# A two-block transformer kernel, one core: the next layer's first two attention units run inside the last network group, and the first network group is normalised between draining attention steps

## The chip, the cores and the metric

The kernel runs on one core of a Trainium2 chip. The metric is device time in microseconds (us) from the first to the last instruction, as the median of several runs. The engines of the core are TensorE (PE; its weight loads are shown as PEld), VectorE (DVE), ScalarE (ACT), GpSimd (POOL) and SyncE (SP), which issues all the DMAs here. Each works through its own instruction stream in order and waits on semaphores for the others.

## The reference

The input is 16 sequences of 256 tokens of width 128. Two modulated blocks follow each other; each is an attention part and a feed-forward part, with layer norms, shifts, scales and gates. The change lies in the feed-forward part of block 0, which is itself a small transformer of DEPTH = 6 layers, with 16 heads of 64 and windows of 32 tokens:

```python
for i in range(DEPTH):
    x = attn_layer(shift_tokens(x), Wqkv[i], q_scale[i], k_scale[i], Wo[i]) + x
    x = ffn_layer(shift_tokens(x), ln_g[i], ln_b[i], W1[i], b1[i], W2[i], b2[i]) + x
```

`shift_tokens` moves half of the features one token down within a sequence. `attn_layer` projects to queries, keys and values, normalises queries and keys per head, rotates them, attends within a window and the one before it, and projects back. `ffn_layer` is a layer norm, a product with W1 whose second half goes through an exact gelu and multiplies the first, and a product with W2.

## The kernel before

`local_layers` holds the six layers. On each engine they are one hardware loop, `Fori(0, DEPTH)`, whose body is a layer; a branch at its end goes back to its start. The residual stream `yT` stays in on-chip memory, features on partitions.

Attention is cut into 64 **units** per layer (`UPL`): 16 sequences times `UPS` = 4, where a unit is 128 tokens of one sequence by 8 heads. Units are software-pipelined by `slot(u)`: slot n runs the projections of unit n (lag 0), the normalisation factors of unit n-1 (lag 1), transposes, scores and softmax of n-2, the values' product of n-3, the transposes of n-4 and the output projection of n-5. So the first slots of a layer hold little work (`was(lag)` is false) and the last five (`Slot(layer, k, NB)`, k = 0 to 4, `has(0)` false) only drain. Slots 0 to 7 and those after the loop are written out; slots 8 on run in an inner loop of four.

In slot n, PE projects keys into PSUM bank `PJ[1]` and queries into `PJ[0]`, ACT squares both (`squares`), DVE multiplies them by the rotary tables (`rotate`, three multiplies each), sums the squares, and in the next slot makes `rn` by a Newton step from ACT's Ln and Exp; POOL adds the halves and multiplies by `rn`. When the queries are rotated, PE projects the values into `PJ[0]`, ACT copies them to `vt`, and SP issues 8 or 10 DMAs of `vt` to `vv` in window order, which unit n's product reads in slot n+3. `vt` has four places, so before ACT writes unit n's values it waits for the DMAs of unit n-4 and, when n is the first or second unit of a sequence, of unit n-2 too, which also read that place.

The network part runs over `NGRP` = 8 **groups** of 512 tokens. A group is turned (`turn`: transposes and layer-norm statistics on DVE, the power on POOL), normalised (`norm`), scaled and shifted into `xnT` and split into a high and a low part (`split`, ACT then DVE), and multiplied (`multiply`: three `chunk`s of 3 + 3 matmuls, three `down`s, ACT `gelu`, DVE `gated`, and DVE `close`, which adds the result to `yT`). The groups use the same PSUM banks as the units: `NA`, `NX`, `Y` = `PJ[1]`, `PJ[0]`, `TA`. The first group is woven into the five draining slots. ACT loads the gelu table after slot 1 of the drain and the Ln/Exp table at the layer's end.

SP waits for the last `close` before it issues the 13 DMAs of the next layer's network weights (`gated_weights_load`), and only then those of unit 0's values. The shifted input of sequence 0 (`shifted_sequence_load`) and the projection weights are already there when the last group starts.

## Time and profile before

| what | value |
|---|---|
| median of 3 runs | 4199.61 us (4196.9 to 4211.38) |
| profiled execution, its own time | 4213.03 us |
| its span, first to last instruction | 4211.2 us |
| busy share of the span: PE, DVE, ACT, POOL | 90%, 76%, 68%, 52% |
| mean granted TensorE clock | 0.948 of 2.4 GHz |

The busy shares are means over stages that differ much. The kernel's other phases are the same in both versions, so what matters is the time at two places of each layer: the drain with the first group, and the passage from one layer's last group to the next layer's first units.

### The profile page before, as it was taken

To read this page: it belongs to the slowest core of one execution; us is meant where nothing else is said; L and a number is where in the kernel's file an instruction comes from. 1 tells how busy PE (TensorE), PEld (TensorE's weight loads), DVE (VectorE), ACT (ScalarE), POOL (GpSimd) and SP (SyncE) were. 2 spreads that over 40 slices of the span, in tenths; PEclk is the share of its full clock that TensorE was granted. 3 is DMA by queue.
4 is the path that set the end of the run, shared out by engine and by line. 5 is a ranking of instruction groups with operands and counts; after the bars stand their busy time and mean duration, and the time that the engine had idled before them with its cause. 6 is when DMAs were issued, how large, how long until landed. Compare 5 with 4: busy or idle time off the path is not lost. (4 is left out here: it accounts for less than half of the span.)

```text
span 4211.2 us, 185670 instructions
## 1 busy us (share of the span) xinstructions
PE 3795.9 (90%) x68782; PEld 2987.9 (71%) x68782; DVE 3201.1 (76%) x9882; ACT 2875.0 (68%) x8531; POOL 2183.3 (52%) x2250
## 2 busy tenths in 40 slices
PE   4656999989999899998899998999989999599997
PEld 3333788857888578886788866888668886377774
DVE  4645788867888678886788867888768887588883
ACT  2223788847888468885688856888568885388883
POOL 1212677736777367773677736777457774300000
PEclk7777999999999999999999998999999999799998
DMA  1001233322333223332233322333223332100000
GB/s 38 1 5 37 73 80 79 80 57 74 79 79 80 56 73 79 79 81 59 71 79 80 79 60 71 79 80 79 64 69 78 79 79 68 33 0 0 0 0 25
DMA packets 306983, 248.72 MB, mean 59 GB/s; under 512 B 74873, under 2 KB 301400, under 8 KB 305880
## 3 DMA queue, kind: packets, MB, share of 16 engines
q1 hardware_dynamic: 306776, 246.02, 23.1%
q8 instruction: 123, 2.02, 0.2%
q14 instruction: 84, 0.69, 0.1%
HBM read 26.70 MB, written 2.12 MB: 7 GB/s over the span
## 5 line engine op out<-in xcount | busy, mean ns | idle before, releaser
L733 ACT ACTIVATE wa_pb<-wa_sc,wa_nm 128x64 f32<-128x64 f32 x3072 | 670.2, 329 | 412.0 <-DVE wa_nm L921 412.0
L1051 POOL TENSOR_TENSOR wa_t<-wa_t,wa_rn 128x512 f32<-128x512 f32 x768 | 785.2, 1043 | 276.2 <-DVE wa_rn L914 270.0
L1057 POOL TENSOR_TENSOR wa_t<-wa_t 128x512 f32<-128x512 f32 x384 | 495.2, 1290 | 550.4 <-DVE wa_t L886 550.3
L884 DVE TENSOR_TENSOR wa_t<-wa_pj,wa_ctab 128x512 f32<-128x512 f32 x768 | 526.2, 685 | 283.0 <-PE wa_ta L537 215.1
L44 PE MATMUL wa_pj<-lw_wqkv_high,wa_xhigh 128*128 128x512 f32 x1152 | 543.9, 472 | 97.7 <-issue 42.6
L742 ACT ACTIVATE wa_sq<-wa_pj 128x512 f32<-128x512 f32 x768 | 488.6, 638 | 151.9 <-PE wa_pj L46 151.7
L1066 POOL TENSOR_TENSOR wa_t<-wa_t 128x512 f32<-128x512 f32 x384 | 490.8, 1278 | 0.0
L46 PE MATMUL wa_pj<-lw_wqkv_high,wa_xlow 128*128 128x512 f32 x1152 | 470.5, 408 | 0.9 <-issue 0.7
L45 PE MATMUL wa_pj<-lw_wqkv_low,wa_xhigh 128*128 128x512 f32 x1152 | 468.0, 406 | 0.0
L930 DVE TENSOR_REDUCE wa_raw<-wa_sq 128x16 f32<-128x1024 f32 x384 | 449.0, 1169 | 0.0
L599 PE MATMUL wa_ob<-wa_oT,wa_wo 128*128 128x128 f32 x3072 | 408.9, 276 | 0.8 <-DVE wa_on L935 0.2
L646 PE MATMUL wa_ob<-wa_vv,wa_pT 64*32 64x65 f32 x24576 | 366.9, 228 | 33.8 <-issue 33.8
L599 PEld LDWEIGHTS wa_ob<-wa_oT,wa_wo 128*128 128x128 f32 x3072 | 376.9, 193 | 2.7 <-issue 2.1
L44 PEld LDWEIGHTS wa_pj<-lw_wqkv_high,wa_xhigh 128*128 128x128 f32 x1152 | 221.9, 193 | 178.4 <-issue 61.3
L636 PE MATMUL wa_sc<-wa_kT,wa_qT 64*32 64x64 f32 x24576 | 338.5, 224 | 0.0
L921 DVE TENSOR_REDUCE wa_nm<-wa_sc 128x8 f32<-128x512 f32 x384 | 265.5, 691 | 90.1 <-PE wa_sc L636 88.3
L646 PEld LDWEIGHTS wa_ob<-wa_vv,wa_pT 64*32 64x32 f32 x24576 | 300.7, 105 | 39.5 <-issue 37.5
L227 POOL TENSOR_TENSOR n_rstd<-n_mv,eps 128x4 f32<-128x4 f32 x32 | 6.4, 201 | 604.1 <-DVE n_mv L210 604.1
L885 DVE TENSOR_TENSOR wa_t<-wa_pj,wa_stab 128x256 f32<-128x256 f32 x768 | 316.8, 413 | 0.0
L886 DVE TENSOR_TENSOR wa_t<-wa_pj,wa_stab 128x256 f32<-128x256 f32 x768 | 316.6, 412 | 0.0
L636 PEld LDWEIGHTS wa_sc<-wa_kT,wa_qT 64*32 64x32 f32 x24576 | 275.9, 105 | 46.5
L46 PEld LDWEIGHTS wa_pj<-lw_wqkv_high,wa_xlow 128*128 128x128 f32 x1152 | 225.5, 196 | 53.8
(260 smaller groups left out, 8741.4 us busy)
## 6 DMA issues: line engine op xcount, KB each, us to landing
wa_vv<-wa_vt SPq DMA_DIRECT2D x2304, 65.0 KB, 2.0
wa_vv<-wa_vt SPq DMA_DIRECT2D x1152, 32.5 KB, 1.9
lw_wqkv<-L_ffn_Wqkv SPq DMA_DIRECT2D x7, 1536.0 KB
lw_xs<-yT SPq DMA_DIRECT2D x97, 64.0 KB, 1.9
lw_xs<-yT SPq DMA_DIRECT2D x97, 63.8 KB, 2.0
lw_fs<-yT SPq DMA_DIRECT2D x48, 128.0 KB
lw_fs<-yT SPq DMA_DIRECT2D x96, 63.8 KB
wa_wo<-L_ffn_Wo SPq DMA_DIRECT2D x7, 512.0 KB, 3.7
```

The lines of the kernel that those rows point to most:

```text
L44: nc.tensor.matmul(out, lhs[0], rhs[0], start=start, stop=False)
L45: nc.tensor.matmul(out, lhs[0], rhs[1], start=False, stop=False)
L46: return nc.tensor.matmul(out, lhs[1], rhs[0], start=False, stop=stop)
L599: last = nc.tensor.matmul(OB[:, 0, Y0:Y0 + 128], wo[:, PR * h + j, :], oT[:, u.tile(5), PR * h + j, :], start=(j == 0), stop=(j == PR - 1) ...
L636: last = nc.tensor.matmul(SC[q, e, p * KEYS:(p + 1) * KEYS], qT[r, u.par(2), p, q], kT[r, h2, p, k0:k0 + KEYS], start=False, stop=True, sk ...
L646: last = nc.tensor.matmul(OB[q, e, p * VW:(p + 1) * VW], pT[r, u.par(3), p, q], vv[r, u.ring(3), n, p, :], start=True, stop=True, skip_gro ...
L733: last = nc.scalar.activation(pb[:, u.par(2), p, e, :], SC[:, e, p * KEYS:(p + 1) * KEYS], ACT.Exp, bias=nm[:, u.par(2), e, p:p + 1])
L742: nc.scalar.activation(sq[:, j * HG:(j + 1) * HG, :], PJ[j][:, :].rearrange("p (h d) -> p h d", h=HG), ACT.Square).then_inc(s.sq_done, 1)
L884: nc.vector.tensor_tensor(t1[:, b, j], x, table(ctab, slice(0, HD)), ALU.mult)
L1051: nc.gpsimd.tensor_tensor(here, here, rn[:, u.par(1), j * HG:(j + 1) * HG].unsqueeze(2).broadcast_to((128, HG, HD)), ALU.mult).then_inc(s. ...
L1057: nc.gpsimd.tensor_tensor(t1[:, b, 0], t1[:, b, 0], t2[:, b, 0], ALU.add).then_inc(s.qadd_done, 1)
L1066: nc.gpsimd.tensor_tensor(t1[:, b, 1], t1[:, b, 1], t2[:, b, 1], ALU.add).then_inc(s.kadd_done, 1)
```

## The change

Three edits, in `local_layers`.

1. Slots 0 and 1 of each layer leave the loop body's start. For layer 0 they stand once ahead of the loop; for every other layer they run in the layer before, in a new function `closing`, which takes the place of `multiply` for the last group. `Slot(..., ahead=1)` counts semaphores as the next layer does. PE mixes the two units' nine-pass projections between the group's chunks, ACT its squares and value copies between the gelus, DVE its rotations and sums between `gated` and `close`; POOL does both slots after its last weight split; SP issues the value DMAs of both units before it branches back to the network weights. After the last layer the two units are also computed, and nothing uses them; SP then waits for their DMAs. The three slots 5 behind, which would need them, don't run.
2. In the drain, `norm(first)` on DVE stands inside slot 1 of the drain, after its addition to `yT`, instead of behind that slot.
3. The first group's scale and shift (`scale_shift`) is a DVE tensor_scalar instead of ACT's Identity, ACT's part of `split` stands directly behind slot 1, and the gelu table is loaded after slot 2 instead of ahead of `norm`.

```diff
         slot(Slot(layer, k, 0))
     for k in range(UPS):
         slot(Slot(layer, k, 1))
@@ -388,7 +389,7 @@
             slot(Slot(layer, k, NB - 1))
 
 
...
@@ -398,7 +399,7 @@
     with eng.Fori(0, NGRP - 3) as loop:
         multiply(LayerGroup(layer, 1, loop), step(turn, 3, loop), step(norm, 2, loop), step(split, 2, loop))
     multiply(LayerGroup(layer, NGRP - 2), nothing, step(norm, NGRP - 1), step(split, NGRP - 1))
-    multiply(LayerGroup(layer, NGRP - 1), nothing, nothing, nothing)
+    closing(LayerGroup(layer, NGRP - 1), Slot(layer, 0, 0, ahead=1), Slot(layer, 1, 0, ahead=1))
 
...
                         shifted_group_load(sp, g, lw, LayerGroup(u.layer, 0), s.fs_ready)
 
+                slot(Slot(0, 0, 0))
+                slot(Slot(0, 1, 0))
...
                     sp.wait_ge(s.y_out, layer * NGRP + 1)
@@ -527,8 +531,13 @@
 
                     sp.wait_ge(s.y_out, layer * NGRP + 2)
                     shifted_sequence_load(sp, g, lw, 0, s.xs_ready)
+                    slot(Slot(layer, 0, 0, ahead=1))
+                    slot(Slot(layer, 1, 0, ahead=1))
 
                 sp.wait_ge(s.w_o, DEPTH * 16 + 16)
+                sp.wait_ge(s.v_ready0, DEPTH * (VDMA[0] * NB) + VDMA[0])
+                sp.wait_ge(s.v_ready1, DEPTH * (VDMA[1] * NB) + VDMA[1])
+                sp.wait_ge(s.xs_ready, DEPTH * (32 * NB) + 64)
 
             @block.tensor
             def _(pe):
...
+                def keys_queries(u):
+                    if u.k == 0:
+                        pe.wait_ge(s.split_done, u.sequence(4, u.lead, 2))
+                    if u.k == 2:
+                        pe.wait_ge(s.split_done, u.sequence(4, u.lead, 4))
+                    if u.was(1):
+                        pe.wait_ge(s.rot_done, u.count(2, 1, 2))
+                    else:
+                        pe.wait_ge(s.w_low, u.layer * WPARTS + (WPARTS * u.ahead + WPARTS))
+                    project(u, PJ[1], 1)
+                    if u.was(1):
+                        pe.wait_ge(s.v_out, u.count(1, 1, 1))
+                    project(u, PJ[0], 0)
+
+                def values(u):
+                    pe.wait_ge(s.rot_done, u.count(2, 0, 1))
+                    project(u, PJ[0], 2)
...
+                def closing(u, one, two):
+                    pe.wait_ge(s.xn_parts, u.n(1, 1))
+                    chunk(u, 0)
+                    keys_queries(one)
+                    chunk(u, 1)
+                    down(u, 0)
+                    values(one)
+                    chunk(u, 2)
+                    keys_queries(two)
+                    down(u, 1)
+                    down(u, 2)
+                    values(two)
+
+                slot(Slot(0, 0, 0))
+                slot(Slot(0, 1, 0))
 
                 with pe.Fori(0, DEPTH) as layer:
                     units(pe, layer, slot, NB - 2)
@@ -719,13 +749,31 @@
                     chunk(first, 2)
                     down(first, 1)
                     down(first, 2)
-                    groups(pe, layer, multiply, turn, norm)
+                    groups(pe, layer, multiply, closing, turn, norm)
 
...
@@ -823,23 +853,34 @@
                     gelu(u, 2)
                     split_next()
 
+                def closing(u, one, two):
+                    gelu(u, 0)
+                    squares(one, 0)
+                    squares(one, 1)
+                    gelu(u, 1)
+                    values(one)
+                    gelu(u, 2)
+                    nc.scalar.preload_act_table_set("natural_log_exp_and_others")
+                    slot(two)
+
+                slot(Slot(0, 0, 0))
+                slot(Slot(0, 1, 0))
+
                 with act.Fori(0, DEPTH) as layer:
                     units(act, layer, slot, NB - 2)
                     first = LayerGroup(layer, 0)
                     slot(Slot(layer, 0, NB))
                     slot(Slot(layer, 1, NB))
-                    nc.scalar.preload_act_table_set("gelu_and_others")
-                    norm(first)
                     split(first)
                     slot(Slot(layer, 2, NB))
+                    nc.scalar.preload_act_table_set("gelu_and_others")
                     gelu(first, 0)
                     slot(Slot(layer, 3, NB))
                     gelu(first, 1)
                     norm(LayerGroup(layer, 1))
                     gelu(first, 2)
                     split(LayerGroup(layer, 1))
-                    groups(act, layer, multiply, None, norm, split)
-                    nc.scalar.preload_act_table_set("natural_log_exp_and_others")
+                    groups(act, layer, multiply, closing, None, norm, split)
 
             @block.vector
             def _(dve):
...
+                def slot(u, between=None):
                     if u.has(0):
-                        dve.wait_ge(s.sq_done, u.count(2, 0, 1))
...
                         col = slice(c0, c0 + 128) if u.loop is None else bass.ds(u.loop * SEQ + c0, 128)
                         nc.vector.tensor_tensor(yT[:, col], OB[:, 0, Y0:Y0 + 128], yT[:, col], ALU.add).then_inc(s.wo_out, 1)
+                    if between:
+                        between()
                     if u.has(0):
-                        dve.wait_ge(s.sq_done, u.count(2, 0, 2))
-                        if u.was(2):
...
@@ -965,6 +1013,13 @@
                                                        rstd[:, t:t + 1], ALU.subtract, ALU.mult)
                     last.then_inc(s.normed, 1)
 
+                def scale_shift(u):
+
+                    dve.wait_ge(s.gated_loaded, u.layer * (16 * GATED_LOADS) + 16 * GATED_LOADS)
+                    dve.wait_ge(s.xn_turned, u.n(1, 1))
+                    nc.vector.tensor_scalar(xnT[:, :], NX[:, :], vec[:, 0:1], vec[:, 1:2], ALU.mult,
+                                            ALU.add).then_inc(s.xn_out, 1)
+
                 def split(u):
 
                     dve.wait_ge(s.xn_out, u.n(2, 2))
...
+                def closing(u, one, two):
+                    gated(u, 0)
+                    rotate(one, 0)
+                    rotate(one, 1)
+                    gated(u, 1)
+                    sums(one)
+                    clamp(one)
+                    gated(u, 2)
+                    rotate(two, 0)
+                    close(u)
+                    rotate(two, 1)
+                    newton(two)
+                    sums(two)
+                    clamp(two)
+
+                slot(Slot(0, 0, 0))
+                slot(Slot(0, 1, 0))
 
                 with dve.Fori(0, DEPTH) as layer:
                     units(dve, layer, slot, NB - 2)
                     first, second = LayerGroup(layer, 0), LayerGroup(layer, 1)
                     slot(Slot(layer, 0, NB))
                     turn(first)
-                    slot(Slot(layer, 1, NB))
-                    norm(first)
+                    slot(Slot(layer, 1, NB), lambda: norm(first))
+                    scale_shift(first)
                     split(first)
                     slot(Slot(layer, 2, NB))
                     turn(second)
@@ -1021,7 +1091,7 @@
                     gated(first, 2)
                     split(second)
                     close(first)
-                    groups(dve, layer, multiply, turn, norm, split)
+                    groups(dve, layer, multiply, closing, turn, norm, split)
 
...
+                def closing(u, one, two):
+                    split_input(0, one.sequence(32, 0, 32), one.sequence(4, 0, 1))
+                    slot(one)
+                    slot(two)
+
+                split_input(0, 32, 1)
+                slot(Slot(0, 0, 0))
+                slot(Slot(0, 1, 0))
+
                 with pool.Fori(0, DEPTH) as layer:
-                    split_input(0, layer * (32 * NB) + 32, layer * (4 * NB) + 1)
                     units(pool, layer, slot, NB - 3)
                     slot(Slot(layer, 0, NB))
                     turn(LayerGroup(layer, 0))
                     turn(LayerGroup(layer, 1))
                     turn(LayerGroup(layer, 2))
-                    groups(pool, layer, multiply, turn)
+                    groups(pool, layer, multiply, closing, turn)
```

How the instructions move on the engines, from the built programs. `wa_pj` is the projection bank (`PJ`, also the group's transposes), `gm_` names belong to the groups, `wa_sc`, `wa_tb`, `wa_ob` take the chunks' products, `wa_ta` the down product.

First place: PE at the end of the layer's body. Before, the last down matmuls are followed by the branch back:

```order
L44 MATMUL wa_sc<-gm_xhigh,lw_w_high 113x512
L45 MATMUL wa_sc<-gm_xlow,lw_w_high 113x512
L46 MATMUL wa_sc<-gm_xhigh,lw_w_low 113x512
L682 REGISTER_ALU
L685 MATMUL wa_ta<-gm_hid,lw_w 128x512
L682 REGISTER_ALU
L685 MATMUL wa_ta<-gm_hid,lw_w 128x512
L701 REGISTER_ALU
L701 COMPARE_AND_BRANCH
```

With the change, the key and query projections of the second unit, the downs, and its value projection stand ahead of that branch:

```order
L45 MATMUL wa_pj<-lw_wqkv_low,wa_xhigh 128x512
L46 MATMUL wa_pj<-lw_wqkv_high,wa_xlow 128x512
L696 REGISTER_ALU
L699 MATMUL wa_ta<-gm_hid,lw_w 128x512
L696 REGISTER_ALU
L699 MATMUL wa_ta<-gm_hid,lw_w 128x512
L572 REGISTER_ALU
L44 MATMUL wa_pj<-lw_wqkv_high,wa_xhigh 128x512
L45 MATMUL wa_pj<-lw_wqkv_low,wa_xhigh 128x512
L46 MATMUL wa_pj<-lw_wqkv_high,wa_xlow 128x512
L731 REGISTER_ALU
L731 COMPARE_AND_BRANCH
```

So the branch moved behind all of unit 1's projections. The slots' nine passes each left the start of the body for this place.

Second place: DVE at the end of the body. Before, `close` is the last that it does:

```order
L980 SCALAR_TENSOR_TENSOR gm_hid<-wa_ob,lw_b,gm_gl 114x512
L976 REGISTER_ALU
L980 SCALAR_TENSOR_TENSOR gm_hid<-wa_sc,lw_b,gm_gl 113x512
L1002 ISA
L986 SCALAR_TENSOR_TENSOR yT<-wa_ta,lw_vec,yT 128x512
L1005 REGISTER_ALU
L1005 COMPARE_AND_BRANCH
```

With the change (from the last group's third `gated` to the branch; L926 to L928 are one rotation, L945 to L952 the Newton step, L934 and L940 the sums):

```order
L923 REGISTER_ALU
L926 TENSOR_TENSOR wa_t<-wa_pj,wa_ctab 128x512
L927 TENSOR_TENSOR wa_t<-wa_pj,wa_stab 128x8x32
L928 TENSOR_TENSOR wa_t<-wa_pj,wa_stab 128x8x32
L945 TENSOR_TENSOR wa_rc<-wa_rg 128x16
L947 SCALAR_TENSOR_TENSOR wa_rc<-wa_rc,wa_ss 128x16
L952 SCALAR_TENSOR_TENSOR wa_rn<-wa_rc,wa_rg 128x16
L934 TENSOR_REDUCE wa_raw<-wa_sq 128x16
L937 REGISTER_ALU
L940 TENSOR_REDUCE wa_ss<-wa_raw 128x16
L1075 REGISTER_ALU
L1075 COMPARE_AND_BRANCH
```

Behind the group's `close` (just ahead of these rows) now stand the keys' rotation of unit 1, the Newton step of unit 0 and the sums of unit 1, and only then the branch.

Third place: ACT in the drain, from the softmax of the drain's slot 1 to the first gelu. Before:

```order
L733 ACTIVATE wa_pb<-wa_sc,wa_nm 128x64 x8
L831 ACT_TABLE_LOAD
L798 ISA
L802 ISA
L803 ACTIVATE gm_xnT<-wa_pj,lw_vec 128x512
L807 ISA
L810 ACTIVATE gm_xhigh<-gm_xnT 128x512
L763 ACTIVATE wa_pT<-wa_tb 128x512
L777 REGISTER_ALU
L778 ACTIVATE wa_oT<-wa_ta 128x512
L814 ISA
```

With the change:

```order
L781 ACTIVATE wa_pb<-wa_sc,wa_nm 128x64 x8
L837 ISA
L840 ACTIVATE gm_xhigh<-gm_xnT 128x512
L803 ACTIVATE wa_pT<-wa_tb 128x512
L817 REGISTER_ALU
L818 ACTIVATE wa_oT<-wa_ta 128x512
L876 ACT_TABLE_LOAD
L844 ISA
L846 ACTIVATE gm_gl<-wa_sc,lw_b 114x512
```

The table load moved from ahead of the group's split to behind the two copies of slot 2, and the scale and shift (L803) left ACT; on DVE the same place reads, with the change (L1012 is `norm`, L1020 `scale_shift`, L1026 `split`):

```order
L962 TENSOR_TENSOR yT<-wa_ob,yT 128x128
L1012 TENSOR_SCALAR gm_xn<-wa_pj,gm_mv,gm_rstd 128x128 x4
L973 REGISTER_ALU
L974 TENSOR_REDUCE wa_nm<-wa_sc 128x8
L979 RECIPROCAL wa_rs<-wa_ob 128x8
L986 TENSOR_TENSOR wa_on<-wa_ob,wa_rs 128x2x4x64
L1018 ISA
L1020 TENSOR_SCALAR gm_xnT<-wa_pj,lw_vec 128x512
L1025 ISA
L1026 TENSOR_TENSOR gm_xlow<-gm_xnT,gm_xhigh 128x512
L962 TENSOR_TENSOR yT<-wa_ob,yT 128x128
```

where L1012 stood behind L986 before.

## Rows read from the trace of the kernel before

**Rows 1.** The page's first line.
```profile
span 4211.2 us, 185670 instructions
```

**Rows 2.** Stretches in a layer: us, busy time by engine, clock, DMA share, GB/s.
```profile
931.40:944.00 12.60, 8.09 (x18) 4.95 (x18) 6.54 (x15) 3.30 (x8) 4.53 (x5) 0.62 0.28 68
944.00:951.60 7.60, 6.04 (x83) 4.54 (x83) 4.90 (x14) 3.58 (x8) 4.72 (x6) 0.78 0.34 85
```

**Rows 3.** The layer loops' branches, PE (all six) and DVE (one passage): ns min/median/max, starts.
```profile
L701 PEldq COMPARE_BRANCH  x6: 76/3308/3717, 927.9 to 3590.4; - x6
...
L1005 DVEq COMPARE_BRANCH  x1: 56/56/56, 929.1 to 929.1; - x1
L1005 DVEq FUSED_REGOPS  x1: 62/62/62, 932.1 to 932.1; - x1
```

**Rows 4.** Timeline at the first passage: start, us, engine, line, operation [idle before].
```profile
921.30 0.76 PE L44 MATMUL wa_sc<-gm_xhigh,lw_w_high 128*114 128x512 f32 x1
...
922.59 0.40 PE L45 MATMUL wa_sc<-gm_xlow,lw_w_high 128*114 128x512 f32 x1
...
922.83 0.40 PE L46 MATMUL wa_sc<-gm_xhigh,lw_w_low 128*114 128x512 f32 x1
...
927.77 0.30 PEld L685 LDWEIGHTS wa_ta<-gm_hid,lw_w 113*128 113x128 f32 x2 [0.88 <-DVE gm_hid L980]
...
929.00 0.75 DVE L986 SCALAR_TENSOR_TENSOR yT<-wa_ta,lw_vec,yT 128x512 f32<-128x512 f32 x1 [1.29 <-PE wa_ta L685]
...
931.42 0.29 PEld L44 LDWEIGHTS wa_pj<-lw_wqkv_high,wa_xhigh 128*128 128x128 f32 x1 [3.36 <-issue]
...
944.05 0.50 PE L44 MATMUL wa_pj<-lw_wqkv_high,wa_xhigh 128*128 128x512 f32 x1 [0.30 <-DVE wa_t L886]
...
948.28 0.69 DVE L884 TENSOR_TENSOR wa_t<-wa_pj,wa_ctab 128x512 f32<-128x512 f32 x1 [2.38 <-PE wa_ta L537]
```

**Rows 5.** The page's costliest groups: busy us, mean ns of one, idle before.
```profile
L884 DVE TENSOR_TENSOR wa_t<-wa_pj,wa_ctab 128x512 f32<-128x512 f32 x768 | 526.2, 685 | 283.0 <-PE wa_ta L537 215.1
...
L742 ACT ACTIVATE wa_sq<-wa_pj 128x512 f32<-128x512 f32 x768 | 488.6, 638 | 151.9 <-PE wa_pj L46 151.7
...
L930 DVE TENSOR_REDUCE wa_raw<-wa_sq 128x16 f32<-128x1024 f32 x384 | 449.0, 1169 | 0.0
```

**Rows 6.** Timeline of the first layer's drain.
```profile
851.43 1.02 POOL L1096 TENSOR_TENSOR gm_rstd<-gm_rstd,mhalf 128x4 f32<-128x4 f32 x1
...
855.63 1.36 DVE L964 TENSOR_SCALAR gm_xn<-wa_pj,gm_mv,gm_rstd 128x128 f32<-128x128 f32 x4
...
856.67 1.28 ACT L831 ACT_TABLE_LOAD   x1
...
857.04 0.65 PE L668 MATMUL wa_pj<-ident,gm_xn 128*128 128x128 f32 x4 [2.36 <-DVE gm_xn L964]
...
861.83 0.49 PE L44 MATMUL wa_sc<-gm_xhigh,lw_w_high 128*114 128x512 f32 x1
```

**Rows 7.** SP's issues after the passage, and the page's row of the value DMAs.
```profile
938.75 0.38 SPq L308 DMA_DIRECT2D lw_vec<-L_ffn_b  x1
939.27 1.76 SPq L491 DMA_DIRECT2D wa_vv<-wa_vt  x3
...
wa_vv<-wa_vt SPq DMA_DIRECT2D x2304, 65.0 KB, 2.0
```

**Rows 8.** ACT's copies to `vt` in slots 2 and 4, and slot 4's softmax.
```profile
950.71 0.60 ACT L788 ACTIVATE wa_vt<-wa_pj 128x512 f32<-128x512 f32 x1 [1.06 <-PE wa_pj L46]
...
964.22 0.60 ACT L788 ACTIVATE wa_vt<-wa_pj 128x512 f32<-128x512 f32 x1
...
965.92 1.75 ACT L733 ACTIVATE wa_pb<-wa_sc,wa_nm 128x64 f32<-128x64 f32 x8 [1.10 <-DVE wa_nm L921]
```

**Rows 9.** PE's weight loads in slot 5.
```profile
973.81 0.38 PEld L646 LDWEIGHTS wa_ob<-wa_vv,wa_pT 64*32 64x32 f32 x34 [1.86 <-issue]
```

**Rows 10.** The next phase's first work after the last layer.
```profile
3593.67 1.56 DVE L2046 SCALAR_TENSOR_TENSOR xT<-yT,mod,xT  x3 [1.43 <-PEq L59]
```

More of the change, by code:

```diff
@@ L323, with __init__ @@
 class Slot:
-    def __init__(self, layer, k, lead, loop=None):
+    def __init__(self, layer, k, lead, loop=None, ahead=0):
         self.layer, self.k, self.lead, self.loop, self.tail = layer, k, lead, loop, lead == NB
+        self.ahead = ahead
     def was(self, lag):
@@ L338, in count @@
     def count(self, per, lag, r):
-        here = self.layer * (UPL * per) + (per * (UPS * self.lead + self.k - lag) + r)
+        here = self.layer * (UPL * per) + (per * (UPL * self.ahead + UPS * self.lead + self.k - lag) + r)
         return here if self.loop is None else here + self.loop * (UPS * per)
     def sequence(self, per, seq, r):
-        here = self.layer * (per * NB) + (per * seq + r)
+        here = self.layer * (per * NB) + (per * (NB * self.ahead + seq) + r)
         return here if self.loop is None else here + self.loop * per
@@ L377, in units @@
 def units(eng, layer, slot, looped):
-    for k in range(UPS):
+    for k in range(2, UPS):
         slot(Slot(layer, k, 0))
@@ L388, in units, with groups @@
             slot(Slot(layer, k, NB - 1))
-def groups(eng, layer, multiply, turn=None, norm=None, split=None):
+def groups(eng, layer, multiply, closing, turn=None, norm=None, split=None):
     def step(f, *at):
@@ L561, in slot @@
                     if u.has(0):
[L562 to L573 removed]
+                        keys_queries(u)
                     if u.has(2):
@@ L618, in slot @@
                     if u.has(0):
-                        pe.wait_ge(s.rot_done, u.count(2, 0, 1))
-                        project(PJ[0], 2).then_inc(s.proj_done, 1)
+                        values(u)
                     if u.has(2):
@@ L757, in slot @@
                     if u.has(0):
-                        squares(1)
+                        squares(u, 1)
                     if u.has(3):
@@ L781, in slot @@
                     if u.has(0):
[L783 to L789 removed]
+                        values(u)
                     if u.has(2):
@@ L798, in norm @@
                     act.wait_ge(s.xn_turned, u.n(1, 1))
-                    if u.has(1):
-                        act.wait_ge(s.xn_parts, u.n(1, 1, 1))
-                    else:
-                        act.wait_ge(s.gated_loaded, u.layer * (16 * GATED_LOADS) + 16 * GATED_LOADS)
+                    act.wait_ge(s.xn_parts, u.n(1, 1, 1))
                     nc.scalar.activation(xnT[:, :], NX[:, :], ACT.Identity, bias=vec[:, 1:2],
```

122 lines of the change are left out of this document (57 added, 65 removed).

## The prediction

> **What bounds the kernel now.** I read the page first, for the span [rows 1] and for which engine is busiest, then the timeline of one layer's end and the next one's start, then the drain, and last what each engine's loop branch costs. PE is the busiest, but the change touches two places of a layer where PE stands still, so its mean share says nothing here.
>
> The first place is the passage between layers [rows 4]. PE starts the last group's first chunk at 921.30, loads the last down weight at 927.77 and then nothing until 931.42. DVE's `close` runs from 929.00 to 929.75. Unit 0's projections begin at 931.42, unit 2's only at 944.05. In these 12.6 us PE works 8.1, at a granted clock of 0.62, and DVE 6.5 [rows 2]: 18 passes, with the chain project, square, rotate, project values, copy exposed twice, because slots 0 and 1 have nothing else in them. What lets slot 2 run is the next row to look at: unit 2's rotation starts at 948.28, when PE has transposed unit 0's queries.
>
> The second place is the drain [rows 6]. The first group's power is done at 852.45, but DVE normalises at 855.63, behind slot 1's softmax work; PE's transposes follow at 857.04 after 2.36 us of idleness, ACT loads its table from 856.67, and the first chunk starts at 861.83.
>
> The passage occurs five times, the drain six times; the branch row has six executions, one per layer [rows 3]. The rest of a layer is not touched.
>
> **The drain's edits.** Times are those of the first layer. `norm(first)` needs the power (852.45) and DVE, free then, so it runs from about 852.5 to 853.9. PE's transposes come when slot 1's products are issued, at 854.7, where PE's idle time before the row at 857.04 begins. The scale and shift on DVE is one operation of 128 x 512 out of PSUM; no row before has it. The nearest are L884 at 0.685 and `close` at 0.75 [rows 4, 5]; I take 0.7, behind DVE's slot 1 work, so it ends at about 856.4. ACT's softmax of slot 1 ends at 856.65 (the table load follows at once), so its half of the split starts there instead of after load, scale and shift, 0.63 or so for each half, and DVE's ends at about 858.0. Slot 2's chain (copy of the weights, addition to yT, transposes, values' product) now starts 2.0 to 2.1 sooner, since PE's idle stretch and ACT's load are gone from ahead of it, so chunk 0 starts at about 859.8 instead of 861.83. The table load is not gone, it stands ahead of the first gelu: copies of slot 2 end at about 859.75, the load at 861.05, the chunk's gate is ready at 860.8. So the gelu waits 0.3, and nothing reads its result for several us. I take 2.05 a layer, six times: **-12.3**. Bounds: 1.0, if DVE's extra operation shifts slot 2, and the 2.36 of PE's idle.
>
> That load is the first place for a rule. The row shows 1.28 us and the next ACT operation starts with the load's end: 856.67 to 857.95, scale and shift right behind [rows 6]. The Trainium skill (ScalarE: Activation LUTs, What ACT_TABLE_LOAD costs) counts 2.66 us per switch, a drain included. By that figure the load ahead of `slot(two)` in the last group would hold unit 1's squares some 1.3 us, 8 us over six layers, and the sum below would be about -31. The trace has no such drain on either side of the load, so I keep 1.28.
>
> **The last group with two units in it.** A pass costs 0.23 to 0.24 at full clock (922.59 to 922.83) [rows 4], a square 0.64, a rotation about 1.3 (0.685 and two of half the width), the sum 1.17 [rows 5], a down about 0.9 (estimate, from 927.77 to the 929.00 at which the last one's result is read). In PE's order: chunk 0 to 923.1, keys and queries of unit 0 to 924.5, chunk 1 to 925.9, down 0 to 926.7. Unit 0's queries are out at 924.6, squared at 925.3, rotated at 926.6, so its values project from 926.7 to 927.4 with no wait. Chunk 2 to 928.8, keys and queries of unit 1 to 930.2, downs 1 and 2 to 931.9 (their `gated` is done at 928.5 and 930.6, since DVE now does rotations and a sum in between). Unit 1's queries are squared at 931.0, behind ACT's load (928.95 to 930.2), rotated at 932.25, and its values project until 932.8. Group and two units so take PE 11.5 us in place of 6.6 for the group alone. DVE goes on: `close` to 933.0, keys' rotation to 934.3, Newton step to 934.9, sums to 936.3. POOL has unit 0's keys normalised at 936.0 and its queries at 937.0.
>
> **The branch.** PE needs 3.3 us for the branch at the body's end (median of six) and DVE 3.0 (929.1 to 932.1) [rows 3]. Before, DVE's lies under PE's; both are paid once. With the change they are still there, and DVE's comes out into the open: DVE is done at 936.3, free at 939.1. PE's last load is at 932.7, so it resumes at 936.15. Before, unit 2's rotation came 4.2 after unit 2's first pass (944.05 to 948.28), at a clock of 0.78 [rows 2, 4]. With the same clock it starts at 940.4: 7.9 earlier. At full clock PE would be through at 938.8 and DVE's branch would set 939.1: 9.2 earlier. After its idle branch PE ran at half clock before (0.62 for the stretch), and the idle time stays, so I take 7.9 for each of five: **-39.5**. Nothing reads unit 2 before that, and POOL and ACT end their parts at 938.3 and 933.8, with room for a branch as long as DVE's.
>
> **SP's queue.** SP issues a value DMA about every 0.63 us (three in 1.76 and the step to the next), eight in 5.1, and they land 2.0 later [rows 7]. Before, the weights' issues end at 939.1, 9.4 after `close`, and lie under slot 0. Now SP is busy with both units' values and the next input until 940.1, then with the weights until 949.5, and unit 2's values, ready at about 943, are issued from 949.5 to 955.8 and land at 957.3. Their reader, PE in slot 5, is later. But ACT may not write unit 4's values until they have landed: 964.22 before [rows 8], 956.3 after, so ACT waits 1.0. Slot 4's softmax starts 1.1 after that copy ends (965.92), so I book nothing; bounds are 0 and 1.5 a passage.
>
> **After the last layer.** Two unused units: unit 1's values are copied at 933.8, issued until 938.9, the input's two DMAs until 940.1, landed at about 942.0. Before, the phase ended with `close` at 929.75, and the next phase's work followed 1.4 later [rows 10]. So **+12.2**, once. Bounds: 9, if the value copies come sooner, and 14. Layer 0's two slots only move ahead of the loop: nothing.
>
> **Sum.** -12.3 - 39.5 + 12.2 = -39.6, against the profiled execution's 4213.0: 4173.4, a ratio of 0.9906. That execution is 13.4 above the median shown; on the median 4199.6 the same ratio gives **4160**.
>
> **The rivals.**
>
> *Half of it is eaten* (0.20). Five engines now share the last group in strict order, and any link can be late: ACT's square of unit 1 behind its table, PE's values behind the rotation, slots 3 and 4 at half clock after the branch, SP's lateness. For it: at the passage the clock stays below full over 20 us [rows 2]. Against: every link of the chain above is a duration of these rows, and PE has other passes to do at all but the last wait. With 4 us a passage lost the sum is -19.6: 4180.
>
> *The code's place costs or gives* (0.12 for a gain). PE stalls inside the written-out slots, as in slot 5, where 35 value products wait 1.86 us for nothing that the profile shows [rows 9]. By the Trainium skill (Runtime: NRT & Kernel Launch, Instruction fetch mechanics) code comes in blocks of 16 KiB of 256 instructions, and a taken branch out of the window waits for its block. Moving code could bring in or remove one such stall in each layer: six times 1.9 is 11 us either way. PE's two slots moved from just behind the loop's start to just ahead of it, so the later slots keep their place in the program, which makes a change unlikely. A gain together with full clock after the branch (five times 1.3) gives -57: 4143.
>
> *The units were hidden anyway* (0.07): the longer last group (4.9 us), the exposed DVE branch and slower first slots take the passage's whole gain but 3 us, -15 + 12.2 - 12.3 = -15 at best, 0 if they take all: 4185 to 4199, no measurable change at that end. Against it stands PE's 12.6 us with 8.1 of half-clock work.
>
> *SP becomes the bound, and the kernel is slower* (0.03). Place: unit 2's values against ACT's write in slot 4. Each us that the weights' 9.4 us of issue grows, now that they follow the values at once, is a us lost per passage beyond the 1.1 of slack. The passages' gain is gone when it takes 17 us, and since the drain's gain and the end's cost cancel, the kernel is slower from there on. At 20 us it would be +15: 4215. Nothing in the rows doubles that issue.
>
> **Numbers.** The forecast case, 4160 with 4150 to 4170 of its own, has 0.58. About 0.3% (12.6 us) is what a measurement of this kernel can tell from no change. Faster by more than that: forecast, gain, eaten and part of the hidden case, 0.89; within it 0.08; slower 0.03. The range, from the gain case to the eaten one, is 4142 to 4182.
>
> **What the profile would show.** The drain: L1012 at about 852.5 and the first chunk 2 us sooner; a table load between the copies and the first gelu. The passage: PE's last weight load before the branch 4.9 later than before in relation to the group's first chunk, the branch again 3.3, unit 2's first pass 7.9 sooner, and its rotation after DVE's branch. The end: the next phase 12 later in relation to the last `close` before. I would be wrong if `values(two)` waited long for its rotation, if the DVE branch grew or POOL got one of 3 us as well, if the value DMAs' lateness went on past slot 4, or if slots 3 to 11 got longer.

## The result: 0.28% faster, where 0.94% was forecast

The changed kernel takes 4191.95 us (median of 11, 4188.97 to 4200.12), the kernel before 4204.82 us (median of 11) on the same chip: a ratio of 0.9972, 95% interval [0.9963, 0.9981]. That is 12 to 13 us, just at the 0.3% (12.6 us) that the prediction set as the bound of what can be told from no change; the interval does leave out 1. 4160 was forecast, 4142 to 4182 its range.

The profiled execution lost 19.0 us of span against [rows 1]. The medians lost less, since the profiled execution of the kernel before lies 8 us above its median and that of the changed one 2 us above:

```profile
span 4192.2 us, 185811 instructions
```

The two places that the edits aim at did get shorter. To see where the rest went, I cut each layer at ACT's copies of the values into `vt` (one for each unit) and at DVE's closes. Sums in us over the six layers (five passages), worked out from the starts and durations of these records:

| stretch | before | changed | difference |
|---|---|---|---|
| up to the end of unit 2's copy, layer 0 | 419.4 | 419.7 | +0.3 |
| passage: last close to the end of unit 2's copy (x5) | 108.2 | 56.1 | -52.1 |
| slots 3 and 4: to the end of unit 4's copy | 81.4 | 105.1 | **+23.7** |
| slots 5 and 6 | 104.0 | 97.3 | -6.7 |
| slots 7 to 12 | 287.3 | 285.2 | -2.1 |
| slots 13 to 63 | 2058.6 | 2059.3 | +0.7 |
| drain: unit 63's copy to the first close | 207.0 | 193.7 | -13.3 |
| groups: first to last close | 326.4 | 347.2 | +20.8 |
| last close of layer 5 to the end of the span | 619.0 | 628.5 | +9.5 |

The groups' +20.8 is 3.46 a layer, the two units in the last group. Five of them belong to the passages: -52.1 + 17.3 = -34.8. The sixth belongs to the end: +13.0. What no term of the forecast holds is slots 3 and 4.

The view of ACT's copies to `vt` names the wait. First the group (count, ns min/median/max, first and last start), then what ended ACT's idle time before it (us, times), then who waited for it. The changed kernel:

```profile
L774 ACT ACTIVATE wa_vt<-wa_pj x386: 587/590/607, 407.2 to 3564.1; 128x512 f32<-128x512 f32 x193
its engine sat idle before it (us, times) until:
  PE wa_pj L46: 31.4, 23
  DMA wa_vv<-wa_vt: 24.5, 9
who waited for it (us, times):
  PEld wa_pj L44: 14.2, 4
```

The same view of before, where PE is the only releaser and nobody waits for the copy:

```profile
L788 ACT ACTIVATE wa_vt<-wa_pj x384: 586/589/599, 406.5 to 3501.7; 128x512 f32<-128x512 f32 x192
its engine sat idle before it (us, times) until:
  PE wa_pj L46: 31.9, 20
who waited for it (us, times):
```

Now SP's value DMAs hold it for 24.5 us, 20.5 of them ahead of unit 4's copies. Here are unit 4's copies of layers 0 and 1 in the changed kernel's timeline, where [rows 8] has 964.22 without a wait:

```profile
438.71 0.60 ACT L774 ACTIVATE wa_vt<-wa_pj 128x512 f32<-128x512 f32 x1 [6.43 <-DMA wa_vv<-wa_vt]
...
964.39 0.60 ACT L774 ACTIVATE wa_vt<-wa_pj 128x512 f32<-128x512 f32 x1 [2.58 <-DMA wa_vv<-wa_vt]
```

And SP's own timeline after the first passage (start, time, line), which answers to [rows 7]:

```profile
942.58 0.52 SPq L275 DMA_DIRECT2D lw_xs<-yT  x1
943.14 0.60 SPq L276 DMA_DIRECT2D lw_xs<-yT  x1
944.41 0.35 SPq L298 DMA_DIRECT2D lw_w<-L_ffn_W  x1
...
946.81 0.73 SPq L305 DMA_DIRECT2D lw_b<-L_ffn_b  x2
947.71 0.23 SPq L301 DMA_DIRECT2D lw_w<-L_ffn_W  x1
948.13 4.22 SPq L305 DMA_DIRECT2D lw_b<-L_ffn_b  x2
...
953.66 0.38 SPq L308 DMA_DIRECT2D lw_vec<-L_ffn_b  x1
954.18 1.76 SPq L492 DMA_DIRECT2D wa_vv<-wa_vt  x3
955.98 1.85 SPq L494 DMA_DIRECT2D wa_vv<-wa_vt  x1
...
961.17 0.59 SPq L496 DMA_DIRECT2D wa_vv<-wa_vt  x1
```

Thirteen weight loads stand between unit 1's and unit 2's values, from 944.41 to 954.18. Unit 2's ten DMAs are issued until 961.76; the last of them lands at 964.37, and ACT's copy of unit 4 starts at 964.39. ACT was free at 961.81. In layer 0 it was free at 432.28 and stood still until 438.71.

### The profile page after: what moved, and what is told of

Same layout as the page of the kernel before. It is cut to its first block and busy times, and to the rows that moved or that the text cites. A ratio compares the mean times of both kernels' runs of the same rounds, so it can differ in the third digit from the quotient of the medians.

```text
span 4192.2 us, 185811 instructions
## 1 busy us (share of the span) xinstructions
PE 3786.9 (90%) x68800; PEld 2983.3 (71%) x68800; DVE 3213.2 (77%) x9907; ACT 2875.8 (69%) x8533; POOL 2195.0 (52%) x2260
## 5 line engine op out<-in xcount | busy, mean ns | idle before, releaser
L926 DVE TENSOR_TENSOR wa_t<-wa_pj,wa_ctab 128x512 f32<-128x512 f32 x772 | 530.1, 687 | 276.7 <-PE wa_ta L546 221.1
L934 DVE TENSOR_REDUCE wa_raw<-wa_sq 128x16 f32<-128x1024 f32 x386 | 451.8, 1171 | 0.0
L928 DVE TENSOR_TENSOR wa_t<-wa_pj,wa_stab 128x256 f32<-128x256 f32 x772 | 320.5, 415 | 0.0
L774 ACT ACTIVATE wa_vt<-wa_pj 128x512 f32<-128x512 f32 x386 | 228.1, 591 | 56.5 <-PE wa_pj L46 31.4
```

The source lines that it names most:

```text
L926: nc.vector.tensor_tensor(t1[:, b, j], x, table(ctab, slice(0, HD)), ALU.mult)
```

## The experiments

Theory A: SP's queue, as just read. Theory B: the slots behind the passage are longer because PE comes out of it at half clock (0.50 of 2.4 GHz from 938.4 to 946.0) and the engines stand in another order; SP's lateness lies beside that. All ratios are to the kernel before, from five rounds. One table for all, in the stretches above (us, one profiled execution of each kernel); the text takes its numbers from it. e_peel and e_peel2 are the same kernel on two chips: what differs in the table by no more than these two rows do (3.7 us in the passages, 1.3 to 1.9 elsewhere) says nothing.

| kernel | passage | slots 3, 4 | 5, 6 | 7 to 12 | 13 to 63 | drain | groups | end |
|---|---|---|---|---|---|---|---|---|
| before | 108.2 | 81.4 | 104.0 | 287.3 | 2058.6 | 207.0 | 326.4 | 619.0 |
| changed | 56.1 | 105.1 | 97.3 | 285.2 | 2059.3 | 193.7 | 347.2 | 628.5 |
| e_once | 55.4 | 81.7 | 103.4 | 283.8 | 2061.1 | 193.2 | 347.2 | 628.8 |
| e_spread | 56.9 | 84.5 | 102.1 | 288.6 | 2061.3 | 193.4 | 347.2 | 628.0 |
| e_half | 56.4 | 82.7 | 104.0 | 294.2 | 2061.2 | 193.6 | 347.1 | 626.1 |
| e_poolonly | 55.0 | 104.7 | 101.1 | 293.1 | 2059.9 | 193.4 | 347.1 | 628.4 |
| e_more | 51.0 | 125.5 | 100.7 | 287.9 | 2061.6 | 193.4 | 347.1 | 628.1 |
| e_order | 109.4 | 115.1 | 100.5 | 283.8 | 2059.6 | 204.7 | 326.4 | 619.5 |
| e_drain | 105.8 | 80.4 | 106.0 | 284.2 | 2058.7 | 191.1 | 326.5 | 619.2 |
| e_closing | 54.0 | 108.3 | 100.8 | 286.8 | 2059.2 | 206.7 | 347.2 | 626.3 |
| e_best | 56.4 | 83.2 | 105.9 | 288.8 | 2060.1 | 193.6 | 347.2 | 627.2 |
| e_peel | 49.6 | 81.5 | 98.6 | 292.1 | 2058.7 | 192.5 | 344.0 | 616.8 |
| e_peel2 | 53.3 | 82.8 | 100.3 | 290.2 | 2059.1 | 192.4 | 344.0 | 618.5 |
| e_unroll | 38.6 | 82.2 | 90.0 | 286.7 | 2051.3 | 192.5 | 343.3 | 622.0 |

### Without the loads: e_once

The loads are issued once, for layer 0. Every layer then uses layer 0's network weights, so the result is not the reference's; the work of the other engines is the same.

```diff
+                gated_weights_load(sp, 0, lw, w, s.gated_loaded)
                 slot(Slot(0, 0, 0))
                 slot(Slot(0, 1, 0))
...
                     sp.wait_ge(s.y_out, layer * NGRP + 1)
-                    gated_weights_load(sp, layer, lw, w, s.gated_loaded)
```

> The changed kernel with SP's thirteen loads of the network's weights issued once, for layer 0, before the two slots ahead of the loop; every layer uses layer 0's W1, W2, b1, gains and b2, so the result is not the reference's. Theory A, SP's queue: the 9.4 us of issue stand between unit 1's and unit 2's value DMAs and hold ACT's write of the values in slot 4, which cost most of the 23.3 us that slots 2 to 5 took longer over six layers. Then ACT's wait for wa_vv in slot 4 is gone and the kernel is 15 to 22 us faster than the changed one: 0.992 to 0.9935 of the kernel before. Theory B, clock and order: slots 2 to 5 are longer because PE comes out of the passage at half clock and the engines stand in another order; SP's lateness lies beside it. Then the ACT wait goes and PE waits elsewhere: 0.996 to 0.998, within 5 us of the changed kernel.

4174.16 us, 0.9923 [0.9909, 0.9938]: 0.0049 below the changed kernel, some 20 us. Slots 3 and 4 are back at 81.7, and PE is again the only one that ACT's copy waits for:

```profile
L774 ACT ACTIVATE wa_vt<-wa_pj x386: 587/589/601, 406.2 to 3544.7; 128x512 f32<-128x512 f32 x193
its engine sat idle before it (us, times) until:
  PE wa_pj L46: 29.9, 22
```

PE comes out of the first passage in the same way, with unit 2's passes 0.42 to 0.43 us apart in its timeline:

```profile
935.48 0.63 PE L44 MATMUL wa_pj<-lw_wqkv_high,wa_xhigh 128*128 128x512 f32 x1
935.90 0.63 PE L45 MATMUL wa_pj<-lw_wqkv_low,wa_xhigh 128*128 128x512 f32 x1
```

So half clock and order are there and the 24 us are not: theory B falls as their cause. e_spread, below, shows it once more with the right result. There half clock lasts as long as in the changed kernel, 13.7 us in three of the five passages (columns as in [rows 2], the clock is third from the end), and its slots 3 and 4 take 84.5:

```profile
934.60:948.30 13.70, 11.13 (x93) 8.22 (x94) 6.18 (x14) 5.38 (x16) 8.51 (x9) 0.50 0.28 68
```

### The dose: e_half, e_spread, e_poolonly, e_more

The loads go by parts: `part` picks which of the thirteen are issued, and `cut` spreads them behind the second sequence's values. The diff is e_spread's. e_half leaves `range(7)` in place and cuts the rest at (7, 9, 10, 11, 13).

```diff
+                    if u.lead == 1:
+                        cut = (0, 4, 6, 9, 13)
+                        gated_weights_load(sp, u.layer, lw, w, s.gated_loaded, range(cut[u.k], cut[u.k + 1]))
...
-                    if u.lead == 1 and u.k == 0:
+                    if u.lead == NB - 1 and u.k == 0:
                         pool.wait_ge(s.gated_loaded, u.layer * (16 * GATED_LOADS) + 16 * GATED_LOADS)
```

> The changed kernel, complete, with the thirteen weight loads issued in pieces of 4, 2, 3 and 4 behind the value DMAs of the second sequence's four units, and POOL's split of W1 in the last sequence. Theory A: as much gain as without the loads, since a slot has 1 to 2.5 us of free issue time on SP and the values have some 7 us of slack there: 15 to 22 us faster than the changed kernel, 0.992 to 0.9935, no wait for wa_vv over 1 us in slot 4. Theory B: 0.996 to 0.998. A third way: the pieces add up, SP stays late through the second sequence, and the waits move to slots 6 to 9: gain of at most 5 us.

> A dose: seven of the thirteen weight loads stay between the two layers' units (W1 and the first chunks' loads, about 4.5 us), six are issued behind the second sequence's values, POOL's split is moved as in the spread one. Theory A: the wait in slot 4 falls by the 4 to 5 us of issue that is gone, so to nothing in the layers where it was under 4 and to about 1 in the others: nearly all of the gain, 12 to 20 us faster than the changed kernel, 0.9925 to 0.994. Theory B: no change, 0.996 to 0.998.

> Control: the changed kernel with only POOL's split of W1 moved from the second sequence to the last one; SP's loads stay where they are. Theory A: nothing, 0.9965 to 0.998, waits for wa_vv in slot 4 as they were (2.6 to 6.4 us). Theory B gives the same. Were the split itself what makes slots 4 to 6 long, it would be 5 us or more faster.

Spread: 0.9942 [0.9922, 0.9961]. Half: 0.9930 [0.9913, 0.9946]. POOL's move alone: 0.9978 [0.9967, 0.9989], slots 3 and 4 as long as in the changed kernel (104.7). Seven loads in the old place cost next to nothing (82.7), thirteen cost 24 us: there is slack, and it ends between them. In time the two doses lie further apart than in number: from the first load to the next value the seven take 3.2 us (3.2 to 4.3 over the layers), the thirteen 9.5 to 11.0, as one DMA of about 3 us is not among the seven (see the end). The spread kernel's median missed its expected upper end of 0.9935, though the wait is gone. Its slots 7 to 12 are longer by 3.4, as they are in half and poolonly by 8 to 9. Later kernels that leave POOL's split alone show 288.8 and 292.1 there too, so the split is not needed for it. What goes along with it is PE's granted clock. The time at 0.50 within slots 7 to 12, summed over six layers, is 20.5 us in e_once (283.8 in the table), 23.9 in the changed kernel (285.2), 30.7 in before and e_best (287.3, 288.8), 37.5 in e_spread and e_peel (288.6, 292.1) and 47.8 in e_half and e_poolonly (294.2, 293.1). Why the clock falls there more often in some kernels was not tried.

```diff
                     gated_weights_load(sp, layer, lw, w, s.gated_loaded)
+                    for j in range(GCH):
+                        for a in range(2):
+                            c0 = a * GLU + j * GW
+                            sp.dma_start(lw.b1x[0:glu_rows(j), a, j:j + 1], ...).then_inc(s.extra, 16)
```

> The dose upwards: the changed kernel with nineteen loads instead of thirteen between the layers' units: the six columns of b1 are loaded a second time into a tile that nobody reads. Theory A: SP's issue is the bound there, so every us of it that is added is a us lost per layer. Issue of a b1 column takes 0.36 us and more, so six take 2.2 to 4 us, and over six layers the kernel is 13 to 24 us slower than the changed one: 1.000 to 1.003 of before, the waits for wa_vv grow by that. Theory B: nothing, 0.9965 to 0.998.

1.0021 [1.0012, 1.0030]: 0.0049 above the changed kernel. The first passage's weights begin at 946.59 and the next values at 959.75; that is 13.2 us, where the changed kernel has 9.8. In the timeline:

```profile
946.59 0.34 SPq L298 DMA_DIRECT2D lw_w<-L_ffn_W  x1
...
957.21 2.41 SPq L517 DMA_DIRECT2D lw_b1x<-L_ffn_b  x6
959.75 2.61 SPq L492 DMA_DIRECT2D wa_vv<-wa_vt  x3
```

Over all six layers the block, from the first load to the next value, takes 77.0 us where the changed kernel's takes 60.6: 16.4 more. Slots 3 and 4 grew by 20.4 and the passages ahead of them shrank by 5.1, as PE was back at full clock after 3.4 us in each of them: 15.3 together. When SP sets the time of slot 4, a sooner unit 2 only waits longer, so these two belong together. Beyond the slack a us of issue is about a us of the kernel (15.3 for 16.4). Counted back from there, the slack ends at a block of some 6 us a layer, an estimate from passages and slots 3 and 4 together (139.1 in e_half, 161.2 in the changed kernel).

### The order on SP alone: e_order

On the kernel before, nothing else changed:

```diff
-                    gated_weights_load(sp, layer, lw, w, s.gated_loaded)
...
+                    if u.k == 1 and u.lead == 0:
+                        gated_weights_load(sp, u.layer, lw, w, s.gated_loaded)
```

> The kernel before, with nothing changed but the place of the thirteen weight loads on SP: behind unit 1's value DMAs and the next input instead of ahead of unit 0's, which is where the changed kernel has them in relation to the units. Theory A, SP's queue: unit 2's values, copied at about 950, are issued from about 960, land at about 968, and ACT's copy in slot 4, at 964.2 before, waits 3 to 4 us in each of five layers and in layer 0: 15 to 25 us slower, 1.0035 to 1.006, with waits for wa_vv on ACT and no other stretch longer. Theory B, clock and order of the closing: nothing, 0.999 to 1.001.

1.0068 [1.0053, 1.0082], some 28 us slower; theory A's sign and place, its size above the expected 15 to 25. The start, up to layer 0's unit 2, is 4.4 us shorter, as the loads left it. Slots 3 and 4 are 33.7 us longer, with one wait of 5.3 to 6.6 in every layer:

```profile
L789 ACT ACTIVATE wa_vt<-wa_pj x384: 587/590/602, 402.5 to 3525.4; 128x512 f32<-128x512 f32 x192
its engine sat idle before it (us, times) until:
  DMA wa_vv<-wa_vt: 35.8, 6
```

No unit in the last group is needed for the wait: the loads' place behind unit 1 makes it.

### One part alone: e_drain, e_closing

e_drain is before with the second and third edit, e_closing is the changed kernel without them.

> The kernel before with the drain's edits alone (first group normalised inside slot 1, scale and shift on DVE, ACT's table load behind slot 2). By the trace of the changed kernel the drain became 13.3 us shorter over six layers. Theory A: the parts are independent, so 12 to 14 us faster than before, 0.9966 to 0.9972. Rival: the sooner first chunk is given back in the groups behind it, 0.999 to 1.000.

> The changed kernel without the drain's edits: only the two units in the last group. Theory A: passages -37, slots 2 to 5 +23, end +13, slots behind -3: about -4 in sum, 0.998 to 1.000, not to be told from no change. Theory B (the drain's gain is lost here and the closing brings the whole gain): 0.997.

Drain alone 0.9954 [0.9940, 0.9968], its drains 15.9 us shorter; that is more than the expected 0.9966 to 0.9972. Closing alone 1.0005 [0.9995, 1.0015], for 0.998 to 1.000 expected: with the loads where they are, the part from which the forecast took three quarters of its gross gain brings nothing at all. What the changed kernel gains is the drain's, and it keeps less than the drain alone gives.

### Kernels that beat both: e_best, e_peel, e_unroll

e_best loads W1 with the next layer's attention weights on its own semaphore, since POOL has long split it, and spreads the other twelve; POOL stays as it was.

```diff
+                    gated_weights_load(sp, (layer + 1) % DEPTH, lw, w, s.w1_loaded, range(1))
+
                     sp.wait_ge(s.wo_out, layer * UPL + UPL)
...
+                        cut = (1, 4, 6, 9, 13)
```

> The changed kernel, complete, with W1 loaded next to the attention weights of the next layer on a semaphore of its own, the other twelve loads behind the values of the second sequence's units (3, 2, 3 and 4), and POOL's split of W1 left in the second sequence. Theory A: slots 2 to 4 as without the loads, and slots 6 to 12 as in the changed kernel (285 instead of 293 us in sum with the split moved): 18 to 26 us faster than the changed kernel, 0.991 to 0.993. Rival: the split's place made no difference and the 8 us were the clock: 0.993 to 0.9945.

4180.4 us, 0.9926 [0.9913, 0.9939]: complete, and as fast as the kernel without the loads. e_peel takes it, and writes the last layer behind a loop over five, with `multiply` in place of `closing`:

```diff
-                with pe.Fori(0, DEPTH) as layer:
+                with pe.Fori(0, DEPTH - 1) as layer:
+                    body(layer, False)
+                body(DEPTH - 1, True)
```

> The kernel with W1 loaded early and the other loads spread, and with the last layer written out behind the loop over five, without the two unused units: tests the term for the end. If it is the units that cost it, the last close to the span's end falls from 627 to 619 us and the last group from 11.9 to 8.45, 12 to 13 us less, and one loop branch moves but does not go: 11 to 14 us faster than the same kernel with the units, 0.989 to 0.991 of before. Rival: a second copy of the layer's code is read for the first time at its end, and PE's stalls for it (1.9 us each) eat it: 0.9925 or slower.

4156.97 us, 0.9888 [0.9873, 0.9903]. The end is 10.4 us shorter and the groups 3.1: the term for the unused units, 13.5 (11.8 by e_peel2's profile). And the passage into the written-out layer, which no branch leads to, took 7.7 instead of 10.0 to 11.5. In its timeline, unit 1's last values pass, unit 2's first, and unit 2's rotation:

```profile
3026.14 0.40 PE L46 MATMUL wa_pj<-lw_wqkv_high,wa_xlow 128*128 128x512 f32 x1
...
3027.59 0.47 PE L44 MATMUL wa_pj<-lw_wqkv_high,wa_xhigh 128*128 128x512 f32 x1 [1.05 <-DVE wa_t L964]
...
3030.89 0.69 DVE L962 TENSOR_TENSOR wa_t<-wa_pj,wa_ctab 128x512 f32<-128x512 f32 x1 [1.59 <-PE wa_ta L561]
```

The same three of the changed kernel, through the branch:

```profile
935.39 0.40 PE L46 MATMUL wa_pj<-lw_wqkv_high,wa_xlow 128*128 128x512 f32 x1
...
939.09 0.79 PE L44 MATMUL wa_pj<-lw_wqkv_high,wa_xhigh 128*128 128x512 f32 x1 [3.31 <-issue]
...
943.76 0.69 DVE L926 TENSOR_TENSOR wa_t<-wa_pj,wa_ctab 128x512 f32<-128x512 f32 x1 [5.23 <-PE wa_ta L546]
```

3.3 us of idleness fall to 1.05, and from the first pass to the rotation it takes 3.3 instead of 4.7. So I wrote all six layers out (`for layer in range(DEPTH - 1)` in place of the loop), and ran e_peel beside it.

> The last layer of the kernel with the last layer written out was entered without a taken branch: PE went on 1.05 us after unit 1's values instead of 3.3 us, its passes then ran 0.23 us apart instead of 0.43, and from the last close to the end of unit 2's copy it took 7.7 us instead of 10.0 to 11.5. Here all six layers are written out, so no layer loop's branch is left. Theory: the branch's 3.3 us of idleness and the half clock that follows it are what is left of the passage, so each of the other four passages falls to 7.7: 9 to 16 us faster, 0.985 to 0.987 of before. Rival: code that is never executed twice is fetched late, PE shows idle time without a releaser of about 2 us in more places, and the gain is gone or turned: 0.989 or more.

> The kernel with the last layer written out once more, for comparison on the same chip with the one that has all six written out: 0.987 to 0.990.

Written out: 4128.24 us, 0.9815 [0.9799, 0.9830]; beside it e_peel again 0.9876 [0.9859, 0.9894]. The five passages took 7.70 to 7.73 each, as expected, at a granted clock of 0.98 to 1.00. The gain was larger than expected, 26 to 28 us. Slots 5 and 6 are 9 to 10 us shorter; PE spent 10.2 us of them at half clock in e_peel and in e_peel2, and none here. Slots 13 to 63 are 7 us shorter, all at full clock in both kernels; it may be the address work or the code's place, and was not tried apart.

## Why the prediction was wrong, by its own steps

**SP's queue** is the step that failed: "so I book nothing; bounds are 0 and 1.5 a passage", and "Layer 0's two slots only move ahead of the loop: nothing". It measured +23.7 us in slots 3 and 4 over six layers, 17 with what slots 5 and 6 gave back. The chain was named right (weights, unit 2's values, ACT's copy in slot 4); the times in it and the price were short. In the first passage, moved by 2.2 us to the same first chunk, SP was to be done with the input at 942.3 and was at 943.7, and the weights at 951.7 and were at 954.0. Unit 2's values took 7.6 instead of 6.3 to issue. The last of them landed at 964.37 instead of 959.5; 0.5 of that is the prediction's own sum, as 955.8 and the 2.0 of [rows 7] make 957.8 and not 957.3. And the price was set by the wrong row: the 1.10 in [rows 8] is the slack of slot 4's softmax, but PE projects the next unit's queries into `PJ[0]`, which that copy empties, and waited for it (14.2 us in the first fence). The closing's gain itself took the slack: counted from the last group's first chunk, slot 4 came sooner and the loads' end 12.7 us later (954.04 from 923.5, where it was 939.1 from 921.30). In layer 0 the loads used to be issued while PE waited for its first weights; now they stand behind unit 1 there too, and it was the largest wait of all, 6.43.

**The passage** was forecast at -39.5 and measured -34.8. Unit 2's first pass came at 939.09, 0.7 later than the forecast's 938.35, and its rotation at 943.76 for 942.6. The forecast ran the passes at the 0.78 of [rows 2]; they ran at half clock. The first row is the first passage, the others are the third one and the fifth:

```profile
938.40:946.00 7.60, 5.46 (x16) 4.28 (x17) 2.37 (x7) 2.60 (x6) 2.95 (x3) 0.50 0.39 85
...
1989.30:1992.70 3.40, 3.24 (x9) 2.57 (x10) 0.12 (x1) 0.20 (x1) 2.13 (x2) 0.50 0.33 78
1992.70:1996.50 3.80, 2.35 (x58) 1.58 (x59) 2.92 (x8) 2.84 (x7) 1.28 (x1) 1.00 0.42 91
...
3040.60:3054.30 13.70, 11.04 (x93) 8.13 (x94) 5.74 (x14) 5.29 (x16) 8.07 (x9) 0.50 0.33 81
```

In the third and fourth passage half clock lasted 3.4 us, and with the longer last group taken off they gained 8.1 and 8.2 us, more than the forecast's 7.9. In the first, second and fifth it lasted 13.7 us, and they gained 6.1 to 6.5. So this term lost its 4.7 us where half clock lasted. The two short passages brought the kernel little, for there ACT then waited longest behind a branch, 5.2 and 5.4 us in slot 4.

The time that PE idles in the branch stayed and the work ahead of it grew, but the clock fell all the same, in all five. The Trainium skill (Runtime: NRT & Kernel Launch, Instruction fetch mechanics) has a taken branch out of the fetched window wait for its block; the 3.31 us here and the 1.05 without the branch agree. The prediction weighed that rule only for the code's place, not for what taking the branch away would bring.

**The drain** was forecast at -12.3 and measured -13.3. From the power's end to the first chunk it took 9.38 us before [rows 6] and 7.2 now (856.84 to 864.02), forecast 7.35; scale and shift took 0.80 for 0.7. In the timeline:

```profile
855.82 1.02 POOL L1166 TENSOR_TENSOR gm_rstd<-gm_rstd,mhalf 128x4 f32<-128x4 f32 x1
...
860.01 0.80 DVE L1020 TENSOR_SCALAR gm_xnT<-wa_pj,lw_vec 128x512 f32<-128x512 f32 x1
...
864.00 1.28 ACT L876 ACT_TABLE_LOAD   x1
...
864.02 0.47 PE L44 MATMUL wa_sc<-gm_xhigh,lw_w_high 128*114 128x512 f32 x1
```

**The table load** in the last group takes 1.28 us, and the squares behind it wait 0.17, for PE:

```profile
931.32 1.28 ACT L863 ACT_TABLE_LOAD   x1
932.78 1.09 ACT L764 ACTIVATE wa_sq<-wa_pj 128x512 f32<-128x512 f32 x2 [0.17 <-PE wa_pj L46]
```

By the 2.66 of the Trainium skill (ScalarE: Activation LUTs, What ACT_TABLE_LOAD costs) the squares could not have started before 933.98. The trace does not show that drain, and the measurement decides.

**The end** was forecast at +12.2 and measured +13.0; taking the unused units away gave 13.5 back, 11.8 in the second profile.

**The sum.** -34.8 + 13.0 - 13.3 and +15.9 elsewhere (slots 3 to 63 and the start) make -19.2, for -39.6. Of the 20.4 between them, 15.9 are slots that the forecast booked at nothing and 4.7 are the passage. The rival "SP becomes the bound" had the right mechanism, with 0.03 because I priced it only from 17 us a passage upwards, where it turns the sign. At 4 us a layer it eats half the gain, and the rival "half of it is eaten", which names SP's lateness among its causes, gave 4180 for that and is 12 us short too. The chance of 0.89 for "faster by more than 0.3%" is also added up wrong: the forecast, gain and eaten cases alone make 0.90. The Trainium skill (DMA: Bandwidth & Descriptors, Rules for kernel authors) says that spreading DMAs over the engines' queues saves the sequencer's issue time alone. In this kernel that time was the bound: the DMA share in the stretch above was 0.39, and e_more's 16.4 us of issue came back as 15.3. No run here issues the loads from another engine.

## What to carry to other kernels

When work is moved sooner, list every queue whose own work does not move with it, give each the new deadline, and price a late buffer by the wait of the engine that refills it and of all that wait for that engine. A queue near its bound has its slack in small pieces: thirteen loads in one block cost 24 us here, seven in the block or pieces of one to four next to nothing. Add up the time of each issue, not their number: one of the thirteen was a third of the block.

## What was not expected of the hardware

One DMA in each set of thirteen loads takes about 3 us to issue, where those beside it mostly take 0.3 to 0.6. With the loads in one block it is the sixth and last column of b1 (the pair of 4.22 above, 3.20 of it for that column). It is not the column that costs it. In every kernel here it is the DMA that comes directly behind the fifth column, whichever that is, and it takes 2.35 to 3.46 us. In e_half the fifth column is followed by three value DMAs, which take 4.56 instead of 1.8:

```profile
964.79 0.57 SPq L302 DMA_DIRECT2D lw_b<-L_ffn_b  x1
965.47 4.56 SPq L496 DMA_DIRECT2D wa_vv<-wa_vt  x3
```

So spreading the loads did not remove these 3 us, it moved them to where SP has slack. What makes them was not tried.

A loop's branch costs more than its idle time: with it gone, a passage took 7.7 us in six of seven cases, for 10.0 to 12.1 with it. Of the 2.3 to 4.4 us between them 2.3 are idleness in the passage shown above (3.31 against 1.05), and PE's granted clock stayed at 0.98 to 1.00 in the six. In the seventh, e_peel2's last passage, it fell for 3.4 us without a branch ahead of it, and the passage took 8.25:

```profile
3034.50:3037.90 3.40, 3.40 (x71) 2.17 (x72) 2.10 (x7) 0.60 (x1) 2.87 (x3) 0.50 0.28 68
```

That the rest of the gain is the clock's alone is likely from these rows and was not tried apart from the code's other changes.
